# Key parts stored and placed one part at a time in a two-layer cross-attention kernel

### Which function is being tuned?

```python
q = (xn @ w_q).reshape(B, N1, HEADS, HEAD_DIM).transpose(0, 2, 1, 3)
kv_proj = (kvn @ w_kv).reshape(B, N2, 2, HEADS, HEAD_DIM).transpose(2, 0, 3, 1, 4)
k, v = (kv_proj[0], kv_proj[1])
attn = jnp.einsum('bhqd,bhkd->bhqk', q, k) * SCALE
...
attn = jax.nn.softmax(attn, axis=-1)
```

### What does the change do?

Each key part is stored by a call of its own and placed into the terms that use it by a call that waits for that part's store alone. The three placements of 48, 32 and 16 partitions become six of 16 partitions. In `k_scr` the order of the parts is turned round. A turn stores the high part, places the queries, places the high part, and then stores and places the mid part and the low part in turn. The first tile of either layer has its own order.

```diff
-            def store_keys(s, n):
-                for part, split in enumerate(("kh_ready", "km_ready", "kl_ready")):
-                    sp.wait_ge(s[split], n + 1)
-                    sp.dma_start(k_scr[n % NBUF, 2 - part].rearrange("(f p) n -> p f n", f=HALF),
-                                 kparts[:, part]).then_inc(s["k_stored"], 16)
-            def place_keys(s, n):
+            def store_key_part(s, n, part):
+                sp.wait_ge(s[("kh_ready", "km_ready", "kl_ready")[part]], n + 1)
+                sp.dma_start(k_scr[n % NBUF, part].rearrange("(f p) n -> p f n", f=HALF),
+                             kparts[:, part]).then_inc(s["k_stored"], 16)
+            def place_key_part(s, n, part):
                 i = n % NBUF
-                sp.wait_ge(s["k_stored"], (n + 1) * 48)
-                for g, run in RUNS:
-                    sp.dma_start(kx[i][HD * g:HD * (g + run)],
-                                 k_scr[i, 3 - run:3].rearrange("p (d h) n -> (p d) h n", d=HD)
-                                 ).then_inc(s["rows_loaded"][i], 16)
+                sp.wait_ge(s["k_stored"], n * 48 + (part + 1) * 16)
+                for term, (_, key_part) in enumerate(SPLIT_TERMS):
+                    if key_part == part:
+                        sp.dma_start(kx[i][HD * term:HD * (term + 1)],
+                                     k_scr[i, part].rearrange("(d h) n -> d h n", d=HD)
+                                     ).then_inc(s["rows_loaded"][i], 16)
+            def later_key_parts(s, n):
+                for part in (1, 2):
+                    store_key_part(s, n, part)
+                    place_key_part(s, n, part)
...
                     store_queries(s, turn + 1)
-                    store_keys(s, turn + 1)
+                    store_key_part(s, turn + 1, 0)
                     place_queries(s, turn + 1)
                     if l == 0:
                         place_fill(s, turn + 1)
-                    place_keys(s, turn + 1)
+                    place_key_part(s, turn + 1, 0)
+                    later_key_parts(s, turn + 1)
...
             place_fill(s, 0)
-            store_keys(s, 0)
+            store_key_part(s, 0, 0)
+            place_key_part(s, 0, 0)
+            store_key_part(s, 0, 1)
+            place_key_part(s, 0, 1)
+            store_key_part(s, 0, 2)
             store_queries(s, 0)
-            place_keys(s, 0)
+            place_key_part(s, 0, 2)
             place_queries(s, 0)
...
             constant_rows(1, 0)
-            store_keys(s, 0)
-            place_keys(s, 0)
+            store_key_part(s, 0, 0)
+            place_key_part(s, 0, 0)
+            later_key_parts(s, 0)
...
-                        pe.wait_ge(s["rows_loaded"][i], (n // NBUF + 1) * 16 * (2 * len(RUNS) + (l == 0)))
+                        pe.wait_ge(s["rows_loaded"][i], (n // NBUF + 1) * 16 * (len(RUNS) + len(SPLIT_TERMS) + (l == 0)))
```

### Where does the old version spend its time?

The page is one execution under the profiler, slowest core; times in us unless marked ns, Lnnn a source line. Parts: engine busy times, 40 slices in busy tenths (PEclk is TensorE's granted clock), DMA queues, the critical chain, the costliest instruction groups (busy, mean ns, idle before and its releaser), DMA issues.

```text
span 635.7 us, 10470 instructions
## 1 busy us (share of the span) xinstructions
PE 495.6 (78%) x3886; PEld 340.2 (54%) x3886; DVE 394.7 (62%) x1205; ACT 245.7 (39%) x534; POOL 132.0 (21%) x147
## 2 busy tenths in 40 slices
PE   0874768898898968946738699899999787778894
PEld 0552445665566735633625466566667455456653
DVE  2369546857857555587886255555555454679873
ACT  2141234545636523433632154355355234212320
POOL 2021111254452542300012012012112000021210
PEclk9997679989968966777798699999899688879997
DMA  6666947436535270040013644663563300000000
GB/s 173 123 200 185 228 85 157 107 88 129 128 66 122 62 175 2 19 98 1 1 44 96 119 108 101 139 132 98 99 123 78 66 3 1 1 7 9 14 16 14
DMA packets 42341, 54.35 MB, mean 85 GB/s; under 512 B 19068, under 2 KB 35260, under 8 KB 40718
## 3 DMA queue, kind: packets, MB, share of 16 engines
q1 hardware_dynamic: 41746, 52.63, 36.3%
q10 hardware_dynamic: 544, 1.05, 0.6%
HBM read 40.53 MB, written 12.95 MB: 84 GB/s over the span
## 4 chain that ended last, share of the span: by engine, by line
PE 42%; DVE 27%; issue 24%; ACT 4%; DMA 2%; POOL 1%; POOLq 0%; SPq 0%; ACTq 0%; DVEq 0%
PE psum L1331 8%; PE psum L1560 4%; DVE arena L959 4%; PE psum L1348 4%; PE psum L1387 3%; PE psum L1314 3%; PE psum L1369 3%; PE psum L1577 3%; PE psum L1433 3%; PE psum L1400 3%; DVE arena L963 3%; DMA arena<-in_ctx_n 2%; DVE arena L933 1%; DVE arena L950 1%; PE psum L1292 1%
## 5 line engine op out<-in xcount | busy, mean ns | idle before, releaser
L1369 PE MATMUL psum<-arena 99*112 99x375 bf16 (+1 forms) x256 | 90.7, 371 | 40.2 <-issue 21.3
L714 ACT ACTIVATE arena<-psum 125x448 f32<-125x448 f32 x192 | 94.4, 542 | 66.8 <-PE psum L1387 65.2
L963 DVE CUSTOM_DVE_ANT_0 arena<-psum,maskqk 112x375 bf16<-112x375 f32 x128 | 68.4, 545 | 52.1 <-issue 51.4
L508 POOL TENSOR_TENSOR arena<-arena 128x750 f32<-128x750 f32 (+1 forms) x32 | 34.4, 1074 | 244.0 <-ACT arena L685 244.0
L959 DVE TENSOR_REDUCE arena<-psum 112x1 f32<-112x375 f32 x128 | 65.8, 541 | 30.4 <-PE psum L1369 29.7
L1387 PEld LDWEIGHTS psum<-arena 102*125 102x125 bf16 x768 | 70.9, 148 | 15.1 <-ACT arena L714 3.5
L1387 PE MATMUL psum<-arena 102*125 102x112 bf16 x768 | 73.8, 231 | 1.7 <-ACT arena L714 1.7
L1369 PEld LDWEIGHTS psum<-arena 99*112 99x112 bf16 (+1 forms) x256 | 34.7, 139 | 71.4 <-issue 37.8
L1331 PE MATMUL psum<-arena,w_k 128*128 128x375 f32 x128 | 63.2, 629 | 1.9 <-DVE arena L933 1.9
L933 DVE SCALAR_TENSOR_TENSOR arena<-psum,b_k,arena 128x375 f32<-128x375 f32 x32 | 19.4, 607 | 65.8 <-PE psum L1331 65.6
L1400 PE MATMUL psum<-arena 125*32 125x112 f32 x1536 | 59.3, 274 | 0.0
(11 more groups left out here) (189 smaller groups left out, 743.4 us busy)
## 6 DMA issues: line engine op xcount, KB each, us to landing
k_scr<-arena SPq DMA_DIRECT2D x48, 187.5 KB, 2.7
arena<-k_scr SPq DMA_DIRECT2D x16, 562.5 KB, 6.2
arena<-k_scr SPq DMA_DIRECT2D x16, 375.0 KB, 7.8
arena<-in_ctx_n SPq DMA_DIRECT2D x8, 375.0 KB
arena<-k_scr SPq DMA_DIRECT2D x16, 187.5 KB, 8.9
arena<-in_ctx_T SPq DMA_DIRECT2D x8, 375.0 KB, 4.2
q_scr<-arena SPq DMA_DIRECT2D x48, 56.0 KB, 2.6
arena<-q_scr SPq DMA_DIRECT2D x16, 168.0 KB, 3.1
```

The source lines that it names most:

```text
L508: pool.tensor_tensor(rest, whole, parts[:, 0], ALU.subtract).then_inc(s[resid], 1)
L714: act.activation(pr[k % NP], t_bank[k % 2][0:KP, 0:GROUP * SQ], ACT.Exp).then_inc(s["p_ready"], 1)
L963: dve.tensor_tensor_reduce(masked[at_bank], s_bank[at_bank][0:SQ, 0:SK], maskqk[:, :], 1.0, -2 * INF, ALU.add, ALU.max, accum_out=nmax[:, ...
L1369: pe.matmul(s_bank[at % NS][0:SQ, 0:SK], qx[i][0:rows, k, :], kx[i][0:rows, k, :], start=True, stop=True).then_inc(s["s_mm"], 1)
```

### How fast was the old version?

| | |
|---|---|
| median of three runs | 638.43 us |
| profiled execution, own time | 637.66 us |
| its span | 635.7 us |
| TensorE matmul / weight load busy | 495.6 us (78%) / 340.2 us (54%) |
| VectorE busy | 394.7 us (62%) |
| ScalarE / GpSimd busy | 245.7 us (39%) / 132.0 us (21%) |
| mean granted TensorE clock | 0.862 of full |
| main DMA queue | 52.63 MB, 36.3% of 16 engines' span |
| chain that ended last | TensorE 42%, VectorE 27%, issue 24%, ScalarE 4%, DMA 2% |

### Faster or slower?

The kernel now needs 1.9% more time.

The changed kernel took 650.38 us in the median (645.66 to 653.54, four runs) against 638.08 us for the kernel before on the same chip: a ratio of 1.0187, 95% interval 1.012 to 1.0254. The profiled execution is the fastest of the four, 645.66 us with a span of 643.7 us, against 637.66 and 635.7 us before.

What follows compares the result with a forecast made beforehand. TensorE's 21.3 us of waits for key placements ahead of the scores bound the possible gain. With 7 us lost (tile 1 of layer 0, SyncE's delay) and 5 won in later tiles, it predicted 640 us, between 631 and 648.

Steps and rivals of the forecast that it cites:

- the wait of TensorE for a tile's key rows: Ahead of a tile's first score matmul: nine waits, 21.3 us in all, the most the change can take away.
- A later store does stand behind the placements issued ahead of it: In the one queue the mid store stands behind the high placements, 6.2 us to landing, the low behind the mid.
- The direction of tile 1: Tile 1 of layer 0, its three parts ready together: the chain only grows longer, adding some 5 us to 5.83.
- the two added landings: Tile 1 of layer 0: two more store landings of 2.7 us each, in a loaded queue, add some 5 us.
- SyncE's delay from tile 0: The first tile's serial stores delay SyncE by 2 us more.
- The bytes stay the same; what the change moves is their order: Late tile: 562.5 KB of the high part may start near 485, leaving 187.5 KB behind the last store.
- the gain of 1 us in each of six or seven later tiles: Late tiles: last placement lands near 500 instead of near 501; about 5 us over six or seven tiles.
- the sum: Whole kernel: 7 us lost, 5 us won.
- the chain from the high store to the first score: Late tile, from 482.2: 2.7 high store, 6.2 mid store, about 5 low store, about 4 last placement: near 500.

Runs made afterwards that it cites:

- strided: Kernel before, its placements of 48 and 32 partitions cut into every third or every second partition, six placements of 16 in all: 631.22 us, ratio 0.9966.

### Why was the prediction wrong?

The forecast was 640 us within 631 to 648, on the slower side of no change; 650.4 us was measured, 1.9% slower and above the range.

**What it had right.** The change acts on the wait of TensorE for a tile's key rows: the idle time ahead of the scores rose from 21.3 to 40.9 us, while VectorE's busy time stayed at 395 us. A later store does stand behind the placements issued ahead of it: a store landed in 2.7 us before, in 4.9 us with the change, and in 2.6 us in a run that placed nothing between the stores. The Trainium skill's page DMA: Bandwidth & Descriptors (section Queues, rings and completion order) says that each DMA engine takes up descriptors in ring order and that a completion mark lands after that engine's earlier writes; the traces agree with it by these landings.

**The direction of tile 1 was right, its size small.** The prediction put 5 us on tile 1 of layer 0 for the two added landings and 2 us on SyncE's delay from tile 0. The wait there grew by 10.2 us, from 5.83 to 16.05. SyncE's delay was 2.1 us, as forecast (the query placements went out at 75.27 instead of 73.17); the chain behind it was the larger part. Half of the growth is there with narrow placements (sixteen neighbouring partitions each) and all stores first, 10.65 us; the interleaved order adds the other half. In the first tile itself the first score came 1.2 us later and cost nothing, since VectorE took it up at 60.35 us, and at 60.22 before.

**The step that failed: "The bytes stay the same; what the change moves is their order", and the gain of 1 us in each of six or seven later tiles from placing the high part early.** The bytes stay, but their rate does not. The change also cuts the placements of 48, 32 and 16 partitions into six of 16 neighbouring partitions, and the sum had no term for it. In the last tile of layer 1 the chain from the high store to the first score was put at 17.9 us and took 19.2, as much as before: the mid store had landed 7.1 us after the high one and not 6.2, the low store 5.8 us later and not 5. Outside tile 1 the wait rose from 15.5 to 24.9 us (21.3 less 5.83, 40.9 less 16.05), where 5 us were to be won. All of that rise is in layer 0 and the first tile of layer 1; the other tiles of layer 1 waited 6.4 us before and 6.2 with the change.

This cut is the main cause of the measured loss. Made alone in the kernel before, with its order of stores and placements kept, it took 649.6 us, ratio 1.0235 (1.0098 to 1.0373): as much as the whole change. With as many placements of the same size, but each taking every third or every second partition, the kernel took 631.2 us, ratio 0.9966 (0.9908 to 1.0024). Number and size of the placements are thus cleared. So is the place that they read from: with all stores first and the same rows read from device memory, a placement landed in 6.6 us in the median with sixteen neighbours and in 3.5 us with every sixth partition. Sixteen neighbours are the cost. In a run with all stores first and the high part placed first, the placements of that last tile moved 136 GB/s over 7 us and needed 2 us more, against 166 GB/s before and 168 strided. The Trainium skill's page SBUF — State Buffer (section Door 1: The DMA port swizzle) says that a transfer's rate hangs on how many of 16 ports its partitions reach, and gives four ports and 104 GB/s for partitions 0 to 15 and eight ports and 189 GB/s for 0 to 31. The trace agrees in direction; with several transfers in flight at once the fall was smaller here, from 166 to 136 GB/s.

**The interleaved order adds no further loss that shows, and costs time once the cut is gone.** With narrow placements the change took 650 us, and the same six placements with all stores first and the high part first 659 us (ratios 1.0187 and 1.0381). From the first score of layer 1 to that of its last tile these two took 141.6 and 150.2 us. An early start is the gain that the prediction looked for in the later tiles; it just repays part of what the cut costs. Against the cut alone in the old order of parts (1.0235), no gain is shown. With rows spread over every sixth partition the order hurts: 638.8 us interleaved (ratio 1.0111), 620.1 us with the stores first (ratio 0.9834). There the wait ahead of the scores was 33.2 against 12.2 us, with 16.0 and 5.4 us in tile 1, and the loss lies in layer 0: the same stretch of layer 1 took 134.5 and 135.1 us. The spread rows also change the placements of the queries, which the cut does not touch, so these two kernels tell what the order is worth among spread rows, and not what the order alone would cost in the kernel before.

Undoing either half alone left the kernel slower than before (spread rows in the interleaved order brought back 0.8 of the 1.9%, stores first with narrow placements brought back nothing); only without both was it not slower. The waits mix both halves too. In tile 1 it was 5.8 us before, 10.7 narrow and 5.4 spread with the stores first, and 16 us with the interleaved order, narrow and spread alike. In all other tiles together it was 24.9 us narrow and 17.2 spread in the interleaved order, 29.1 and 6.8 with the stores first.

In the profiled execution the wait of 19.6 us more became 8.0 us of time; 4.9 us came back in the last turn of layer 0, which ran at a granted clock of 0.81 and not 0.69. Between the medians the difference is 12.3 us.

### What carries over to other kernels?

When a transfer is cut, ask which partitions each piece covers and not only how many bytes it has: sixteen neighbours took the rate from 166 to 136 GB/s, sixteen spread ones did not. Breaking up a chain of stores and reads paid here only where the parts become ready far apart and the pieces are slow, and no kernel that did it was faster than the one before. Where the parts are ready together, it added 5 us to the wait of tile 1. A piece that starts early also stands ahead of the next store in the queue: a store landed in 4.9 us there, and in 2.6 us with nothing placed ahead of it.

### What did the runs show of the hardware?

Two kernels built to tell causes apart came out faster than the kernel before: its placements halved by heads, with half the row per partition, took 626.97 us (ratio 0.9884, 0.9834 to 0.9934), and spread rows with the stores first took 620.11 us (ratio 0.9834, 0.9747 to 0.9921). Why halving by heads helps was not taken apart; its wait ahead of the scores was 15.8 us in all, against 21.3 before. With the spread rows and the stores first the main queue's packets took 32.0% of a span of 618.0 us, or 198 us of 16 engines, against 231 us (36.3% of 635.7) before for the same 52.63 MB. Spread rows cost issue time instead: the six key placements of the last tile took SyncE 4.74 us to issue, and 2.62 us with neighbouring rows and the stores first.
